# A residual graph network with a skip LSTM: half-batch jobs for the length-one LSTM, begun inside the first stage

## What was changed

The jobs of segment length one hold 64 time steps of one half of the batch, where they held 32 time steps of the whole batch; jobs 0 and 1 need the first 16 pairs alone. The first three steps are written out gate by gate on each engine: gate I of step 0 stands on TensorE between the first stage's slots NK and NK + 1, and the remaining gates behind the last product. The sort's three parts stand in slots NK - 1, NK and NK + 1 of VectorE, behind the sum of u, where all of them stood in slot NK + 1 ahead of it. The sort's matmuls go to the banks of u, where they went to those of z. GpSimd makes the sort keys ahead of its last two slots. The gate tiles lie in another order in SBUF. `ORDER` stays as it is.

```diff
-    JW = {1: [32] * 8, 2: [32] * 4, 3: [32, 32, 21], 4: [32, 32]}
-    STEPS = lstm_steps(T, SK, JW)
+    JOBS = {1: [[(64 * t, 32, h), (64 * t + 32, 32, h)] for t, h in ((0, 0), (1, 0), (0, 1), (1, 1), (2, 0), (2, 1), (3, 0), (3, 1))]}
+    for p, sizes in ((2, (32, 32, 32, 32)), (3, (32, 32, 21)), (4, (32, 32))):
+        JOBS[p] = [[(sum(sizes[:j]), nw, h) for h in range(2)] for j, nw in enumerate(sizes)]
+    STEPS = lstm_steps(T, SK, JOBS)
     NS = len(STEPS)
...
+    EARLY = 3
+    assert all(STEPS[n]["p"] == 1 for n in range(EARLY)) and all(h == 0 for n in range(2) for w0, nw, h in STEPS[n]["parts"])
...
-        stages(pool, NK, 0, 6, first)
+        stages(pool, NK - 2, 0, 6, first)
...
-        for i in range(NK, NK + 4):
+        for i in range(NK - 2, NK + 4):
             first(i, i % 2)
...
+        def activate(n, g):
+            st, par = STEPS[n], n % 2
+            act.wait_ge(gate_ps[g], (st["full"] if g == GATE_F else n) + 1)
+            if g == GATE_O and n > 1:
+                ge(act, h_split, STEPS[n - 2]["kept"])
+                if STEPS[n - 2]["final"]:
+                    act.wait_ge(last_h, 1)
+            elif g != GATE_O:
+                ge(act, c_ready, n - 1)
+                if g == GATE_G:
+                    ge(act, tanh_ready, n - 1)
+            r = GATE_ROW[g]
+            nc.scalar.activation(flat(gate[g][par], st), ps[:, 2 * g:2 * g + len(st["parts"]), 0:st["nw"] * HB], GATE_FUNC[g],
+                                 bias=bias_gate[:, st["p"] - 1, r:r + 1]).then_inc(gate_sb[g], 1)
+        first(NK, 0)
+        first(NK + 1, 1)
         act.wait_ge(bias_ready, 1)
-        for n, st in enumerate(STEPS):
-            p, s, nw, par = st["p"], st["s"], st["nw"], n % 2
+        activate(0, GATE_I)
+        first(NK + 2, 0)
+        first(NK + 3, 1)
+        act.wait_ge(graph_dve, ENDS_AT)
+        activate(0, GATE_G)
+        activate(1, GATE_I)
+        activate(1, GATE_G)
+        tanh_cell(0)
+        activate(0, GATE_O)
+        activate(2, GATE_I)
+        tanh_cell(1)
+        activate(1, GATE_O)
+        activate(2, GATE_G)
+        activate(2, GATE_O)
+        for n in range(EARLY, NS):
+            st = STEPS[n]
             for g in range(4):
-                if g == GATE_F and s == 0:
+                if g == GATE_F and st["s"] == 0:
                     continue
-                act.wait_ge(gate_ps[g], (st["full"] if g == GATE_F else n) + 1)
-                if g == GATE_O and n > 1:
-                    ge(act, h_split, STEPS[n - 2]["kept"])
-                    if STEPS[n - 2]["final"]:
-                        act.wait_ge(last_h, 1)
-                elif g != GATE_O:
-                    ge(act, c_ready, n - 1)
-                    if g == GATE_G:
-                        ge(act, tanh_ready, n - 1)
-                if g == GATE_O and n < 2:
-                    act.wait_ge(graph_dve, ORDER_AT)
-                r = GATE_ROW[g]
-                nc.scalar.activation(flat(gate[g][par], nw), ps[:, 2 * g:2 * g + 2, 0:nw * HB], GATE_FUNC[g],
-                                     bias=bias_gate[:, p - 1, r:r + 1]).then_inc(gate_sb[g], 1)
-                if g == GATE_G and n > 0 and s == 0:
+                activate(n, g)
...
-        def edge_order():
+        def edges_below():
             dve.wait_ge(pool_prep, KEYS)
             for j in range(ET):
                 last = nc.vector.tensor_scalar(less[:, j, :], key_row[:, :], key_col[:, j:j + 1], None, ALU.is_lt)
             link(last)
+        def edge_ranks():
             for j in range(ET):
                 last = nc.vector.reduce_sum(rank[:, j:j + 1], less[:, j, :], AX_X)
             link(last)
+        def edge_order():
             for j in range(ET):
                 last = nc.vector.tensor_scalar(order[:, j, :], iota_row[:, :], rank[:, j:j + 1], None, ALU.is_equal)
             link(last)
+            dve.wait_ge(small_in, 16 * 4)
+            nc.vector.tensor_tensor(bias_gate[:, :, :], bias_ih[:, :, :], bias_hh[:, :, :], ALU.add).then_inc(bias_ready, 1)
...
-            if isinstance(i, int) and i == NK + 1:
-                edge_order()
...
+            for at, part in ((NK - 1, edges_below), (NK, edge_ranks), (NK + 1, edge_order)):
+                if isinstance(i, int) and i == at:
+                    part()
...
             if isinstance(i, int) and i == NK + 2:
                 sorted_ends()
-            if valid(i - 4):
-                h2_low(i, par)
-        stages(dve, NK, 4, 6, first)
...
+        stages(dve, NK - 2, 6, 6, first)
...
-        for n in range(NS):
-            if n == 0:
-                new_cell(0)
-                continue
+        new_cell(0)
+        new_cell(1)
+        new_state(0)
+        low_state(0)
+        new_state(1)
+        new_cell(2)
+        low_state(1)
+        for n in range(EARLY, NS):
...
             pe.wait_ge(graph_dve, ORDER_AT)
-            pe.wait_ge(z_split, NK)
+            pe.wait_ge(u_sum, NK)
...
-        stages(pe, NK, 3, 6, first)
-        for s in (z_split, h1_sum, u_sum, h2_high):
-            pe.wait_ge(s, NK)
-        pe.wait_ge(wl_split, NK)
-        pe.wait_ge(graph_dve, ENDS_AT)
+        stages(pe, NK, 0, 6, first)
...
+        def pass_of(n, g, kind, part, rows, first, last):
+            st = STEPS[n]
+            c = slice(GATE_ROW[g] * D, (GATE_ROW[g] + 1) * D)
+            for k, w in enumerate((wl_hi, wl_lo) if part == "hi" else (wl_hi,)):
+                for b, r in enumerate(rows):
+                    ins = mm(ps[:, 2 * g + b, 0:st["nw"] * HB], w[:, kind, st["p"] - 1, c], r, first and k == 0, last)
+            if last:
+                ins.then_inc(gate_ps[g], 1)
+        def gate_of(n, g):
+            st = STEPS[n]
+            ge(pe, gate_sb[g], n)
+            for part, t in (("hi", hT_hi), ("lo", hT_lo)):
+                pass_of(n, g, 0, part, banks(windows(t, st["p"]), st), part == "hi", part == "lo")
...
+        first(NK, 0)
+        pe.wait_ge(z_split, NK)
+        pe.wait_ge(h2_split, NK // 2)
+        pe.wait_ge(wl_split, 2)
+        gate_of(0, GATE_I)
+        first(NK + 1, 1)
+        sorted_ends()
+        first(NK + 2, 0)
+        pe.wait_ge(h1_sum, NK)
+        gate_of(0, GATE_G)
+        gate_of(1, GATE_I)
+        gate_of(1, GATE_G)
+        pe.wait_ge(h2_split, NK)
+        gate_of(0, GATE_O)
+        gate_of(2, GATE_I)
+        gate_of(1, GATE_O)
+        gate_of(2, GATE_G)
+        gate_of(2, GATE_O)
+        pe.wait_ge(wl_split, NK)
+        pe.wait_ge(graph_dve, ENDS_AT)
+        for n in range(EARLY, NS):
+            gates(n, STEPS[n])
```

More of the change, by code:

```diff
@@ L36, with lstm_steps @@
 SLOT = {(2, 0): 0, (2, 1): 1, (2, 2): 2, (2, 3): 1, (3, 0): 0, (3, 1): 2, (3, 2): 0, (4, 0): 1, (4, 1): 2}
-def lstm_steps(T, skips, job_windows):
-    starts = {}
+def lstm_steps(T, skips, jobs):
+    spans = {}
     for p in range(1, skips + 1):
[L43 to L48, removed]
+        for job, parts in enumerate(jobs[p]):
+            spans[p, job] = {(t, h) for w0, nw, h in parts for t in range(w0 * p, (w0 + nw) * p)}
+        assert sum(len(spans[p, job]) for job in range(len(jobs[p]))) == 2 * (T // p) * p
+    assert sorted(ORDER) == sorted((p, j, s) for p, j in spans for s in range(p))
     steps, full, kept = [], 0, 0
     for p, job, s in ORDER:
-        w0, nw = starts[p, job]
+        parts = jobs[p][job]
         final = p == skips and s == p - 1
         kept += not final
-        steps.append(dict(p=p, job=job, s=s, w0=w0, nw=nw, slot=SLOT.get((p, job)), t0=w0 * p, t1=(w0 + nw) * p,
+        steps.append(dict(p=p, job=job, s=s, parts=parts, nw=parts[0][1], slot=SLOT.get((p, job)), span=spans[p, job],
                           full=full, final=final, kept=kept))
@@ L59, in lstm_steps @@
     for n, st in enumerate(steps):
-        below = [m for m, o in enumerate(steps) if o["s"] == o["p"] - 1 and o["p"] < st["p"] and o["t0"] < st["t1"] and st["t0"] < o["t1"]]
+        below = [m for m, o in enumerate(steps) if o["s"] == o["p"] - 1 and o["p"] < st["p"] and o["span"] & st["span"]]
         assert all(m < n for m in below)
@@ L165, in build @@
     cell = [sb("lstm", f"cell{i}", [P, 2, 512]) for i in range(3)]
-    gate = [[sb("lstm", f"gate{g}_{i}", [P, 2, 512]) for i in range(2)] for g in range(4)]
     tanh_c = [sb("lstm", f"tanh_c{i}", [P, 2, 512]) for i in range(2)]
+    gate = [[None, None] for g in range(4)]
+    for g in (GATE_F, GATE_O, GATE_G, GATE_I):
+        for i in (1, 0):
+            gate[g][i] = sb("lstm", f"gate{g}_{i}", [P, 2, 512])
     stacks["lstm"].close()
@@ L284, in valid, with banks @@
         return not isinstance(j, int) or 0 <= j < n
-    def halves(view, w0, nw, s):
-        return [view[:, bass.ds(w0, nw), s, h * HB:(h + 1) * HB] for h in range(2)]
+    def banks(view, st):
+        return [view[:, bass.ds(w0, nw), st["s"], h * HB:(h + 1) * HB] for w0, nw, h in st["parts"]]
     def windows(t, p):
@@ L292, in windows, with flat @@
```

(94 more changed lines are left out.)

## The computation

```python
def gnn0(x, adj, Wg0, bg0, Wg1, bg1, Wih, Whh, bih, bhh):          # x [64, 256, 128]: B, T, features
    h = relu(einsum('ts,bsh->bth', adj, x @ Wg0 + bg0))
    h = relu(einsum('ts,bsh->bth', adj, h @ Wg1 + bg1))
    for p in range(1, 5):
        nw = T // p
        wins = h[:, :nw * p, :].reshape(B * nw, p, H)
        last = lstm_last(Wih[p - 1], Whh[p - 1], bih[p - 1], bhh[p - 1], wins)   # gates i, f, g, o; zero start
        h = h.at[:, arange(nw) * p + (p - 1), :].set(last.reshape(B, nw, H))
    return h

x = layernorm(x + gnn0(x, adj, ...))
x = layernorm(x + gnn1(x, W_lin, W_val, a, W_out, adj, src, dst))  # attention over 256 edges, softmax by source
```

## Baseline

| | before |
|---|---|
| median of three runs | 496.27 us (494.72 to 496.45) |
| the profiled execution | 495.5 us, span 493.5 us |
| TensorE matmuls busy | 457.0 us (93%) |
| VectorE, ScalarE, GpSimd busy | 373.7, 311.0, 96.9 us |
| mean granted TensorE clock | 0.958 |
| gate activation on ScalarE (L564), mean of 115 | 1087 ns |
| tanh of the cell on ScalarE (L541), mean of 24 | 1022 ns |
| TensorE busy, 80 to 100 us | 15.27 of 20 us, granted clock 0.66 |
| TensorE busy, 200 to 300 us | 100.00 of 100 us, granted clock 1.00 |

### Its profile

One profiled execution on the slowest core, in us unless ns is written; L12 is line 12 of the kernel. 1 busy time (PEld: TensorE's weight loads), 2 busy tenths in 40 slices (PEclk: granted clock), 3 DMA queues, 4 the chain that ended last, 5 costly groups with the idle time before them and its releaser, 6 DMA issues. The chain is left out here.

```text
span 493.5 us, 7445 instructions
## 1 busy us (share of the span) xinstructions
PE 457.0 (93%) x2410; PEld 388.5 (79%) x2410; DVE 373.7 (76%) x762; ACT 311.0 (63%) x446; POOL 96.9 (20%) x103
## 2 busy tenths in 40 slices
PE   5999996899999999999999999995589999998992
PEld 4998896777777877878899777774478888888991
DVE  3677778359877867866787787646899999688885
ACT  4766673389567576555565554445778885725897
POOL 4445554100000000000001122101132323133420
PEclk9999998599999999999999999999599999989997
DMA  6522120000000000000000000000221210000223
GB/s 201 184 65 63 44 62 3 0 1 0 1 0 0 1 1 1 1 0 1 0 1 1 0 1 1 0 1 1 64 85 44 65 43 0 2 2 11 95 104 130
DMA packets 8442, 15.83 MB, mean 32 GB/s; under 512 B 1504, under 2 KB 1888, under 8 KB 8160
## 3 DMA queue, kind: packets, MB, share of 16 engines
q1 hardware_dynamic: 8352, 15.49, 9.7%
q0 software_dynamic: 64, 0.00, 0.0%
HBM read 11.29 MB, written 4.19 MB: 31 GB/s over the span
## 5 line engine op out<-in xcount | busy, mean ns | idle before, releaser
L564 ACT ACTIVATE gate<-ps,bias_gate 128x1024 f32<-128x1024 f32 (+1 forms) x115 | 119.2, 1087 | 52.2 <-PE ps L1008 51.0
L1008 PE MATMUL ps<-hT_hi,wl_hi 128*128 128x512 f32 (+1 forms) x230 | 73.0, 400 | 1.4 <-ACT hT_hi L525 1.4
L1008 PE MATMUL ps<-hT_hi,wl_lo 128*128 128x512 f32 (+1 forms) x230 | 72.7, 398 | 0.0
L1008 PE MATMUL ps<-hT_lo,wl_hi 128*128 128x512 f32 (+1 forms) x230 | 68.8, 398 | 0.0
L813 DVE TENSOR_TENSOR gate<-gate,tanh_c 128x1024 f32<-128x1024 f32 (+1 forms) x31 | 39.1, 1261 | 37.1 <-ACT tanh_c L541 36.8
L451 POOL TENSOR_TENSOR h_whole<-hT_hi,hT_lo 128x1024 f32<-128x1024 f32 x6 | 15.0, 2508 | 231.2 <-PE ps L1008 231.2
L1008 PEld LDWEIGHTS ps<-hT_hi,wl_hi 128*128 128x128 f32 x230 | 43.4, 191 | 12.1 <-issue 1.7
L1008 PEld LDWEIGHTS ps<-hT_hi,wl_lo 128*128 128x128 f32 x230 | 43.5, 190 | 10.8
L1008 PEld LDWEIGHTS ps<-hT_lo,wl_hi 128*128 128x128 f32 x230 | 43.3, 190 | 10.9
L541 ACT ACTIVATE tanh_c<-cell 128x1024 f32<-128x1024 f32 (+1 forms) x24 | 24.5, 1022 | 38.0 <-DVE cell L778 21.0
L1008 PE MATMUL ps<-h_rec_hi,wl_hi 128*128 128x512 f32 (+1 forms) x128 | 38.5, 382 | 0.1
(11 more groups left out here) (156 smaller groups left out, 968.1 us busy)
## 6 DMA issues: line engine op xcount, KB each, us to landing
xs<-in_x SPq DMA_DIRECT2D x32, 256.0 KB, 2.6
out<-res SPq DMA_DIRECT2D x14, 256.0 KB, 2.0
wl_raw<-in_WihT SPq DMA_DIRECT2D x1, 1024.0 KB, 5.1
wl_raw<-in_WhhT SPq DMA_DIRECT2D x1, 1024.0 KB, 4.9
out<-res_last SPq DMA_DIRECT2D x2, 256.0 KB, 2.0
adjT_raw<-in_adjT SPq DMA_DIRECT2D x1, 256.0 KB, 2.8
layers_raw<-in_layers SPq DMA_DIRECT2D x1, 192.5 KB, 3.7
lin_raw<-in_linear SPq DMA_DIRECT2D x1, 192.0 KB, 2.3
```

Of the source, the lines that this page charges most:

```text
L564: nc.scalar.activation(flat(gate[g][par], nw), ps[:, 2 * g:2 * g + 2, 0:nw * HB], GATE_FUNC[g], bias=bias_gate[:, p - 1, r:r + 1]).then_in ...
L1008: return nc.tensor.matmul(out_, lhsT, rhs, start=start, stop=stop, skip_group_check=True)
```

## On the chip

Run time stayed within half a per cent, down by 0.43%.

| | before | after |
|---|---|---|
| median | 495.39 us (494.26 to 496.45, 8 runs) | 492.42 us (492.02 to 494.22, 8 runs) |
| ratio after to before | | 0.9957, 95% interval 0.9941 to 0.9974 |
| span of the profiled execution | 493.5 us | 490.3 us |
| mean granted TensorE clock | 0.958 | 0.974 |

The change makes the kernel 0.43% faster, 2.1 us by the ratio (1.3 to 2.9 us by its interval) and 3.0 us by the medians.

The account below looks back on a forecast made before the run. TensorE was taken to bound the kernel through the LSTM stage. The seam gives 8.1 us, step 4 takes back 3.6 us, leaving 4.5 us and a forecast of 491.8 us, range 488.5 to 495.0.

Parts of the forecast that it names:

- The hole at step 4: In the LSTM, step 4 waits for step 2's state until 107.6 us, TensorE free at 104.6: gives back 3.6 us.
- The new schedule of the seam: First stage to LSTM, after: drain at full clock from 80.1 us, so step 3 starts near 100.3 us, 8.1 us earlier.
- The old schedule of the seam: First stage to LSTM, before: six gates of 1.42 us from 99.85 us, so step 3 starts near 108.4 us.
- The stages behind the LSTM: After the LSTM: all stages shift unchanged, keeping the 4.5 us left.
- the outcome within half a per cent: Whole kernel: time after within half a per cent of before, chance 0.23, against 0.70 for faster and 0.07 for slower.
- The way to the other side: Seam and step 4: new 3 us hole drops the clock, drain stalls stay, gain eaten: 497.5 us; chance of slower 0.07.

## Afterwards

### Why the prediction was right in direction and path, and too large in one term

**The main cause.** The change mends the seam between the first stage and the LSTM and opens a new hole behind it. It gains because the sort no longer holds VectorE for 2 us in one slot, so TensorE has no hole of 2.23 us there and its clock stays at 1.00. In each of the three profiles with a hole of 2.23 to 2.26 us at that place the clock fell to 0.50 behind it; in each of the three without the hole it stayed at 1.00. The change gains only 0.43% because, with half-batch jobs, the first length-two step (step 4) needs the state of the last length-one step but one (step 2), and TensorE waits 2.77 us for it and runs 0.67 us longer over that step. With one more length-one step put in between, the kernel took 487.87 us, ratio 0.9859 (0.9842 to 0.9875) to before, where the change as it stands has 0.9957 (0.9941 to 0.9974). The same reordering of the kernel before gave 1.0005 (0.999 to 1.002).

**Which part of the change carries the gain.** In us of a kernel of 494.3 us, by the ratios, each against its own runs of before: the sort spread alone gains 5.0 (3.5 to 6.5); the early half-batch steps alone gain 0.6 (-0.6 to 1.7); both as changed gain 2.1 (1.3 to 2.9); both without the new dependency gain 7.0 (6.2 to 7.8). The medians give 3.8, 0.2, 3.0 and 6.4 us. So the early steps are worth 2.0 to 2.6 us on top of the sort as long as their dependency is covered, and as they stand they cost 0.8 to 2.9 us of what the sort alone gives. The worth is clear of noise, since the times of those two do not overlap (487.80 to 488.14 us with the dependency covered, 488.78 to 491.66 us with the sort alone); the cost is clear by the intervals of the ratios. The sizes are rough: the sort alone ran four times, in two groups more than 2 us apart, and the kernel before had a median of 495.39 us beside the change and of 494.27 us beside the other three. The prediction summed the two parts and did not ask what each is worth.

**The hole at step 4: right.** The prediction gave back 3.6 us: 3.0 us of waiting for the high half of the state and 0.6 us for the low one. Measured were 2.77 us and a step longer by 0.67 us, 3.44 us together. The chain of the forecast (gate G of step 3, tanh, product, casts) is the one that the trace shows.

**The new schedule of the seam: right.** The prediction had step 3, the last step ahead of the new hole, start 20.2 us behind the end of the last full slot of the first stage (80.1 to 100.3 us). In the trace after it is 101.22 - 81.45 = 19.8 us, at full clock throughout.

**The old schedule of the seam: the mis-sized term.** The 8.1 us that the seam was forecast to give were counted against one profile of before, in which step 3 started at 108.37 us, 28.3 us behind the last full slot. That profile had a longer stretch at the low clock than the other two profiles with the same hole: 0.50 from 84 to 96 us, with TensorE busy all of 86 to 92 us. In the run of the old schedule with only the order of later steps changed, the clock was back by 92 us and step 3 started 24.7 us behind the last full slot. So the term varies by 3.6 us between two profiles with the same instructions, and the 8.1 us rest on the larger of the two. With 3.6 us less, the sum is 8.1 - 3.6 - 3.6 = 0.9 us, with the full term 4.5 us; the 2.1 us by the ratio and 3.0 us by the medians lie between. The longer stretch seems to be the rarer one: the profile of before has a mean granted clock of 0.958, as only two of 15 further runs of that kernel have, and the other 13 have 0.967 to 0.971, near the 0.968 of the profile with only the order changed. This mean is over the whole kernel, so it is a hint and no proof.

**The stages behind the LSTM: unchanged here, not in every run.** The prediction let all later stages shift unchanged. In the profiles before and after they do, with 153.7 us from the last LSTM matmuls to the end in both. In the profiles of the sort alone and of the order alone the clock fell once more in the edge stage, and the same stretch took 155.3 us. A difference of 1.6 us between two spans can thus come from a place that the change does not touch.

**How near it came.** The time fell into the range, near its middle, and that is in part luck: the gain by the medians was 1.5 us smaller than forecast (3.0 against 4.5 us), and the median before was itself 0.9 us lower with eight runs (495.39 us) than with the first three (496.27 us). By the ratio the gain is 0.43% (0.26 to 0.59%), so what came is the outcome within half a per cent, which had a chance of 0.23, and not the one that had 0.70.

**The way to the other side: not taken in the profile.** The prediction named a fall of the clock in the new 3 us hole. In the profiled run the clock read 1.00 in the windows on both sides of the hole, in which TensorE did nothing from 105.70 to 108.47 us. Single runs of the change reach 494.22 us; they left no trace, so whether the clock fell there in those stays open.

### What to carry to other kernels

Before a job is cut another way to start earlier, write down for its first consumers which producer comes last, and how many steps of the slowest chain lie between: here one step of 4.5 us (101.22 to 105.70 us) stood where the state needed 7.2 us (from 101.22 us, when TensorE turned from that state's step to the next, to 107.65 + 0.76 us), and one more independent step in between brought 3.4 us in the traces, more than the 2.0 to 2.6 us that the early start is worth. A side task that holds a shared engine in one slot of a draining pipeline can cost more than the 2 us that it takes, by the clock that TensorE loses behind the hole: the sort spread alone gave 3.8 us by the medians and 5.0 us by the ratio. Spread it over slots in which that engine waits anyway. And a term that rests on the length of a low-clock stretch should be taken from more than one profile.

### What the runs showed of the hardware

A hole does not have one price. The same wait of 2.2 us was followed by 12 us at the lower clock level in one run and by some 4 us in two others (0.58 over 84 to 88 us with only the order changed; 0.67 and 0.50 over 86 to 90 us with the early steps alone), while holes of 1.00, 0.48 and 1.43 us with the sort alone, and of 2.77 us at step 4, both as changed and with the early steps alone, left the clock at 1.00. At the kernel's start the same matmuls reached full speed at 8.56 us in one run and at 11.16 us in another, and the first stage ended 1.27 us later in the second. Over the six profiles the two go together: full speed from 8.56, 9.32, 9.46, 10.57, 11.16 and 11.20 us, and the last `x_lo` of the first stage at 69.97, 70.31, 70.42, 70.92, 71.24 and 71.32 us in the same order. The granted clock reads 1.00 over these first microseconds in all six.

The Trainium skill says of this, in TensorE: Matmul & The Clock Gate, section "Part 1: The HAM clock gate (the "warmup" mystery)", that the gate's window is "free-running — it doesn't reset when your kernel starts", so that the number of slow matmuls changes from run to run. The traces here agree that the number changes, with the 8.56 and 11.16 us just given; what its window does when a kernel starts no run here shows.
